# Self-attention stage: unrolled, with masked keys, DMA transposes and three score buffers

## The diff under test

- All 256 steps are unrolled on every engine, and numbered k.
- Keys are stored twice, once with the odd heads' rows at zero and once with the even ones' (KM), by VectorE when keys are rounded; a score product contracts over the 32 rows of a pair of heads, with unmasked queries. GpSimd's masking (QM) goes.
- SyncE issues a transposing DMA from RN to a new SBUF buffer (PF, four deep) for each step. TensorE's eight transposes go, and VectorE's move to bf16 reads PF in SBUF in place of PSUM, five heads behind its maximum (LAG).
- The PSUM that the transposes held becomes a third score buffer.
- The product of the reciprocal with 1/delta (the rounding factor) moves from GpSimd to VectorE.
- The output accumulators alternate by tile, and the output steps come later in the next tile. The negated maxima have four slots.

```diff
+LAG = 5
-        KT1 = kq16[:, DC * B * S:2 * DC * B * S].rearrange("p (k n) -> p k n", k=DC)
+        KM = [x.rearrange("p (k n) -> p k n", k=DC) for x in (kq16[:, DC * B * S:2 * DC * B * S], a2_all[:, SAB * S // 2:].bitcast(BF16))]
-        QM = et_all[:, 0:S].bitcast(BF16).rearrange("p (h q) -> p h q", h=H)
+        PF = a2_all[:, 0:SAB * S // 2].bitcast(F16).rearrange("p (i c q) -> p i c q", i=SAB, c=TB)
+        SC = [SP[:, 0:2, :], SP[:, 2:4, :], TP[:]]
...
# SyncE
+            for k in range(T * H):
+                i = k % SAB
+                sp.wait_ge(signal("sa_rn"), k + 1)
+                if k >= SAB:
+                    sp.wait_ge(signal("sa_pt"), k - SAB + 1)
+                sp.dma_start_transpose(PF[:, i], RN[:, i, :]).then_inc(signal(f"sa_tp{i}"), 16)
...
# GpSimd
+            def sa_round(k):
+                i = k % SAB
+                pool.wait_ge(signal("sa_fac"), k + 1)
+                if k >= SAB:
+                    pool.wait_ge(signal(f"sa_tp{i}"), k // SAB * 16)
-                g.tensor_tensor(rfac[:, i:i + 1], rrec[:, i:i + 1], inv[:, 3:4], ALU.mult)
-                g.drain()
                 g.tensor_scalar(RN[:, i, :], EX[:, i, :], rfac[:, i:i + 1], HROUND, ALU.mult, ALU.add).then_inc(signal("sa_rn"), 1)
-                    if h % 2 and not last:
-                        sa_mask(t + 1, h // 2)
...
# TensorE
+            def sa_scores(k):
+                t, h = divmod(k, H)
+                half, j, u = h // HH, h % HH // 2, h % 2
+                rows_of = slice(j * 2 * HD, (j + 1) * 2 * HD)
+                if k >= len(SC):
+                    pe.wait_ge(signal("sa_exp"), k - len(SC) + 1)
                 for c in range(2):
+                    at = t // TB * S + c * 512
+                    mm = pe.matmul(SC[k % len(SC)][:, c, :], QT1[rows_of, half, t * P:(t + 1) * P], KM[u][rows_of, half, at:at + 512],
+                                   start=True, stop=True)
                 mm.then_inc(signal("sa_sp"), 1)
...
+            for k in range(T * H + H):
+                if k < T * H:
+                    sa_scores(k)
+                if k >= H and k % H == LAG + 4:
+                    sa_out_transposes(k // H - 1)
+                if k >= H and k % H == LAG + 8:
+                    sa_out_projection(k // H - 1)
+                if LAG < k <= T * H + LAG:
+                    sa_values(k - LAG - 1)
...
# VectorE, rounding of keys
+                    if i == 1:
+                        v.tensor_scalar(dst, st, 127.0, parity[:, 0:1], ALU.min, ALU.mult)
+                        v.tensor_scalar(odd, st, 127.0, parity[:, 1:2], ALU.min, ALU.mult).then_inc(signal("a_q"), 1)
...
# VectorE, self-attention
+            def sa_factor(k):
+                i = k % SAB
+                dve.wait_ge(signal("sa_rec"), k + 1)
+                if k >= SAB:
+                    dve.wait_ge(signal("sa_rn"), k - SAB + 1)
+                v.tensor_tensor(rfac[:, i:i + 1], rrec[:, i:i + 1], inv[:, 3:4], ALU.mult).then_inc(signal("sa_fac"), 1)
+            def sa_evacuate(k):
+                dve.wait_ge(signal(f"sa_tp{k % SAB}"), (k // SAB + 1) * 16)
+                if k >= 2:
                     dve.wait_ge(signal("sa_pv"), k - 1)
-                v.tensor_scalar(PT[:, h % 2, :], TP16[h % 2], -HROUND, 255.0, ALU.add, ALU.min).then_inc(signal("sa_pt"), 1)
+                v.tensor_scalar(PT[:, k % 2, :], PF[:, k % SAB].rearrange("p c q -> p (c q)"), -HROUND, 255.0, ALU.add, ALU.min).then_inc(signal("sa_pt"), 1)
...
+            for k in range(T * H + H):
+                if k < T * H:
+                    sa_max(k)
+                if 1 <= k <= T * H:
+                    sa_reciprocal(k - 1)
+                if LAG <= k < T * H + LAG:
+                    sa_evacuate(k - LAG)
+                if 1 <= k <= T * H:
+                    sa_factor(k - 1)
+                if k >= H and k % H == LAG + 8:
+                    sa_residual(k // H - 1)
+                if k >= H and k % H == LAG + 9:
+                    statistics(k // H - 1, k % 2, 1)
```

More of the change, by code:

```diff
@@ L188, in program @@
         e_all = E[:].rearrange("p i n -> p (i n)")
+        PF = a2_all[:, 0:SAB * S // 2].bitcast(F16).rearrange("p (i c q) -> p i c q", i=SAB, c=TB)
         RN = e_all[:, 0:SAB * S // 2].bitcast(F16).rearrange("p (i n) -> p i n", i=SAB)
-        nmx = sb("nmx", [P, 2])
-        nms = sb("nms", [P, 2])
+        nmx = sb("nmx", [P, SAB])
+        nms = sb("nms", [P, SAB])
         rsum = sb("rsum", [P, SAB])
@@ L443, in _ @@
             powers(8, signal("mv0"), T, 2, mv[0][:, :, 1], 1.0, 1e-5, TB, T)
[L444 to L448, removed]
             def sa_bias(t):
                 g.tensor_tensor(row(X, t), row(X, t), rows["L3_xattn_a1_bo"][:], ALU.add).then_inc(signal("sa_b"), 1)
[L454 to L459, removed]
-                g.tensor_tensor(rfac[:, i:i + 1], rrec[:, i:i + 1], inv[:, 3:4], ALU.mult)
-                g.drain()
-                g.tensor_scalar(RN[:, i, :], EX[:, i, :], rfac[:, i:i + 1], HROUND, ALU.mult, ALU.add).then_inc(signal("sa_rn"), 1)
-            def sa_tile(t, last):
-                for h in range(H):
-                    sa_round(t, h)
-                    if h % 2 and not last:
-                        sa_mask(t + 1, h // 2)
-                    if h == 4:
-                        sa_bias(t)
-            pool.wait_ge(signal("a_q"), 6 * NCH)
[L474 to L479, removed]
+            def sa_round(k):
[3 more added lines that the diff above has]
+                    pool.wait_ge(signal(f"sa_tp{i}"), k // SAB * 16)
+                g.tensor_scalar(RN[:, i, :], EX[:, i, :], rfac[:, i:i + 1], HROUND, ALU.mult, ALU.add).then_inc(signal("sa_rn"), 1)
+            pool.wait_ge(signal("a_q"), 6 * NCH)
+            for k in range(T * H):
+                sa_round(k)
+                if k % H == 4:
+                    sa_bias(k // H)
             powers(9, signal("mv1"), T, 3, mv[1][:, :, 1], 1.0, 1e-5)
@@ L776, in sa_scores @@
                 for c in range(2):
-                    mm = pe.matmul(SP[:, 2 * (h % 2) + c, :], QM[:, h, :],
-                                   KT1[:, h // HH, b * S + c * 512:b * S + (c + 1) * 512], start=True, stop=True)
+                    at = t // TB * S + c * 512
+                    mm = pe.matmul(SC[k % len(SC)][:, c, :], QT1[rows_of, half, t * P:(t + 1) * P], KM[u][rows_of, half, at:at + 512],
+                                   start=True, stop=True)
                 mm.then_inc(signal("sa_sp"), 1)
[L781 to L785, removed]
-                for c in range(TB):
-                    mm = pe.transpose(TP16[h % 2][:, c * P:(c + 1) * P], RN[:, h % SAB, c * P:(c + 1) * P], ident16[:])
-                mm.then_inc(signal("sa_tp"), 1)
@@ L790, in sa_values @@
[L790 to L796, removed]
+            def sa_values(k):
+                t, h = divmod(k, H)
+                pe.wait_ge(signal("sa_pt"), k + 1)
+                if h == 0 and t >= 2:
+                    pe.wait_ge(signal("sa_x"), t - 1)
+                for c in range(TB):
+                    mm = pe.matmul(MP[:, t % 2, h * HD:(h + 1) * HD], PT[:, k % 2, c * P:(c + 1) * P],
+                                   V1[:, t // TB * TB + c, h * HD:(h + 1) * HD], start=c == 0, stop=c == TB - 1)
@@ L801, in sa_out_transposes @@
                 pe.wait_ge(signal("sa_on"), t + 1)
-                if not (isinstance(t, int) and t == 0):
-                    pe.wait_ge(signal("sa_x"), t)
                 for k in range(DC):
-                    mm = pe.transpose(MP[:, 1, k * P:(k + 1) * P], on[:, k * P:(k + 1) * P], ident[:])
+                    mm = pe.transpose(MP[:, t % 2, k * P:(k + 1) * P], on[:, k * P:(k + 1) * P], ident[:])
                 mm.then_inc(signal("sa_otp"), 1)
@@ L810, in sa_out_projection @@
                 for k in range(DC):
-                    mm = pe.matmul(MP[:, 1, 0:D], OT[:, k, :], W["L3_xattn_a1_wo"][:, k, :], start=k == 0, stop=k == DC - 1)
+                    mm = pe.matmul(MP[:, t % 2, 0:D], OT[:, k, :], W["L3_xattn_a1_wo"][:, k, :], start=k == 0, stop=k == DC - 1)
                 mm.then_inc(signal("sa_yp"), 1)
[L814 to L842, removed]
+            for k in range(T * H + H):
[7 more added lines that the diff above has]
+                    sa_values(k - LAG - 1)
             pe.wait_ge(signal("sa_x"), T)
@@ L1048, in _, with sa_exponentials @@
             act_chunks(qkv_chunk)
-            def sa_exponentials(t, h):
-                k = t * H + h
-                i = h % 2
+            def sa_exponentials(k):
+                i = k % SAB
                 act.wait_ge(signal("sa_max"), k + 1)
@@ L1054, in sa_exponentials @@
                 act.wait_ge(signal("sa_nms"), k + 1)
-                if not (isinstance(t, int) and k < SAB):
+                if k >= SAB:
                     act.wait_ge(signal("sa_rn"), k - SAB + 1)
-                s.activation(EX[:, h % SAB, :], SP[:, 2 * (h % 2):2 * (h % 2) + 2, :].rearrange("p a n -> p (a n)"), ACT.Exp,
```

(86 more changed lines are left out.)

## What the kernel has to compute

```python
def _fq(x, delta, zp, n_bits):
    xi = _round_ste(x / delta) + zp
    xq = jnp.clip(xi, 0.0, 2.0 ** n_bits - 1.0)
    return (xq - zp) * delta

def _attn(x, ctx, wq, wk, wv, wo, bo, dq, dk, dv, dw):
    q = (x @ wq).reshape(b, n, H, DH).transpose(0, 2, 1, 3)
    k = (ctx @ wk).reshape(b, m, H, DH).transpose(0, 2, 1, 3)
    v = (ctx @ wv).reshape(b, m, H, DH).transpose(0, 2, 1, 3)
    sim = jnp.einsum('bhid,bhjd->bhij', _fq(q, dq, 128.0, 8), _fq(k, dk, 128.0, 8)) * SCALE
    attn = jax.nn.softmax(sim, axis=-1)
    out = jnp.einsum('bhij,bhjd->bhid', _fq(attn, dw, 0.0, 8), _fq(v, dv, 128.0, 8))
    out = out.transpose(0, 2, 1, 3).reshape(b, n, D)
    return out @ wo + bo
```

## Where the time went without the edit

| | |
|---|---|
| median of 3 runs | 1329.39 us (1328.32 to 1331.77) |
| profiled execution | 1332.59 us, span 1330.9 us |
| busy over the span | PE 80%, PEld 55%, DVE 70%, ACT 57%, POOL 51% |
| mean granted TensorE clock | 0.931 |
| DMA over the span | 21.42 MB, mean 16 GB/s |
| chain that ended last, largest engines | PE 45%, DVE 25%, issue 15%, ACT 7% |
| its costliest line | L1339 (maximum of the scores), 10% |

### Profiler output for the unedited kernel

One profiled execution on the slowest core, in us unless ns is written; L12 is line 12 of the kernel. 1 busy time (PEld: TensorE's weight loads), 2 busy tenths in 40 slices (PEclk: granted clock), 3 DMA queues, 4 the chain that ended last, 5 costly groups with the idle time before them and its releaser, 6 DMA issues.

```text
span 1330.9 us, 27612 instructions
## 1 busy us (share of the span) xinstructions
PE 1061.3 (80%) x10055; PEld 734.1 (55%) x10055; DVE 930.4 (70%) x1430; ACT 757.4 (57%) x1432; POOL 675.3 (51%) x892
## 2 busy tenths in 40 slices
PE   4889858898999986776777676777775666799998
PEld 3677646677666653444555454554544444465565
DVE  2887847887222247999999999999996599622211
ACT  3666636666312246888887888888885465412110
POOL 3444545674000005888888888888885675300000
PEclk8899979999999998999898999999898597699999
DMA  5600001100000100000000000000000000000000
GB/s 159 176 19 6 6 19 49 65 1 2 1 1 0 64 0 1 2 0 0 0 0 0 0 1 1 0 0 0 0 0 0 1 1 1 1 0 16 16 16 16
DMA packets 28611, 21.42 MB, mean 16 GB/s; under 512 B 12731, under 2 KB 27005, under 8 KB 28285
## 3 DMA queue, kind: packets, MB, share of 16 engines
q1 hardware_dynamic: 28541, 20.43, 5.3%
HBM read 15.68 MB, written 4.19 MB: 15 GB/s over the span
## 4 chain that ended last, share of the span: by engine, by line
PE 45%; DVE 25%; issue 15%; ACT 7%; POOL 4%; POOLq 2%; SPq 2%; DVEq 1%; DMA 0%; ACTq 0%
DVE nmx L1339 10%; PE MP L707 8%; PE SP L858 8%; PE SP L777 5%; PE SP L728 4%; PE MP L652 4%; PE MP L596 3%; DVE sm L1204 3%; DVE mx L1188 3%; PE TP L632 2%; DVE ET L1351 2%; POOLq L461 2%; PE MP L666 2%; PE SP L613 2%; PE SP L756 2%
## 5 line engine op out<-in xcount | busy, mean ns | idle before, releaser
L1339 DVE TENSOR_REDUCE nmx<-SP 128x1 f32<-128x1024 f32 x256 | 311.8, 1218 | 14.0 <-PE SP L777 13.3
L1057 ACT ACTIVATE hT<-SP,nms,sim_scale 128x1024 f32<-128x1024 f32 x256 | 308.3, 1204 | 12.1
L462 POOL TENSOR_SCALAR E<-hT,rfac 128x1024 f16<-128x1024 f32 x256 | 287.3, 1122 | 43.4 <-issue 43.2
L777 PE MATMUL SP<-kq,ET 128*128 128x512 bf16 x512 | 166.6, 410 | 97.5 <-ACT hT L1057 93.3
L787 PEld LDWEIGHTS TP<-ident,E 128*128 128x128 f16 x2048 | 138.8, 103 | 100.6 <-POOL E L462 63.0
L787 PE MATMUL TP<-ident,E 128*128 128x128 f16 x2048 | 168.7, 229 | 17.7 <-POOL E L462 17.1
L1351 DVE TENSOR_SCALAR ET<-TP 128x1024 bf16<-128x1024 f16 x256 | 173.7, 679 | 1.7 <-PE TP L787 1.4
L1188 DVE TENSOR_REDUCE mx<-SP 128x16 f32<-128x1232 f32 x64 | 91.7, 1432 | 78.1 <-PE SP L613 49.1
L1053 ACT ACTIVATE nms<-nmx,sim_scale 128x1 f32<-128x1 f32 x256 | 75.4, 294 | 84.2 <-DVE nmx L1339 83.3
L795 PE MATMUL MP<-V,ET 128*128 128x16 bf16 x2048 | 90.8, 171 | 32.2 <-DVE ET L1351 16.3
L378 POOL TENSOR_TENSOR E<-E,rec 128x1232 f32<-128x1232 f32 x32 | 72.0, 2250 | 85.5 <-DVE rec L1209 68.3
(11 more groups left out here) (197 smaller groups left out, 1938.1 us busy)
## 6 DMA issues: line engine op xcount, KB each, us to landing
X<-in_x SPq DMA_DIRECT2D x4, 512.0 KB, 8.0
big<-in_L_xattn_W SPq DMA_DIRECT2D x2, 1024.0 KB, 11.1
scratch<-AT SPq DMA_DIRECT2D x4, 512.0 KB, 3.1
A<-scratch SPq DMA_DIRECT2D x2, 1024.0 KB, 5.3
big<-in_L_xattn_ff_w SPq DMA_DIRECT2D x1, 2048.0 KB, 8.7
out<-X SPq DMA_DIRECT2D x4, 512.0 KB, 2.9
w_L_xattn_ff_w<-in_L_xattn_ff_w SPq DMA_DIRECT2D x1, 1024.0 KB, 9.0
A<-in_L_xattn_Wk SPq DMA_DIRECT2D x3, 256.0 KB, 6.0
```

The lines of the kernel that those rows point to most:

```text
L462: g.tensor_scalar(RN[:, i, :], EX[:, i, :], rfac[:, i:i + 1], HROUND, ALU.mult, ALU.add).then_inc(signal("sa_rn"), 1)
L777: mm = pe.matmul(SP[:, 2 * (h % 2) + c, :], QM[:, h, :], KT1[:, h // HH, b * S + c * 512:b * S + (c + 1) * 512], start=True, stop=True)
L1057: s.activation(EX[:, h % SAB, :], SP[:, 2 * (h % 2):2 * (h % 2) + 2, :].rearrange("p a n -> p (a n)"), ACT.Exp, bias=nms[:, h % 2:h % 2 + ...
L1339: v.tensor_reduce(nmx[:, h % 2:h % 2 + 1], SP[:, 2 * (h % 2):2 * (h % 2) + 2, :].rearrange("p a n -> p (a n)"), AX, ALU.max, negate=True). ...
```

## A guess before measuring

The prediction took VectorE to bound the self-attention, at 2.04 us a head falling to about 1.89: 0.15 us over 256 heads is 38 us, other changes cancelling, so 1329 - 38 = 1291 us, range 1266 to 1540.

## Timing with the edit

Run time went down by 2.3%.

The changed kernel takes 1298.53 us (median of 4 runs, 1298.03 to 1299.64), the kernel before 1329.55 us beside it. The ratio is 0.9766, with a 95% interval of 0.9754 to 0.9779: 31.0 us less, where 38 were forecast.

A forecast was written before the change was run, and what follows sets the result against it.

The forecast's parts named there:

- VectorE is the limit: In the self-attention VectorE bounds the stage, busy 193.02 of 200 us, so removing TensorE's transposes pays only through VectorE.
- The move at 0.41 us: VectorE's move to bf16, reading f16 from SBUF in place of PSUM, falls from 0.679 to about 0.41 us.
- The rounding factor at 0.15 us: The rounding factor adds one small instruction to VectorE in each head, about 0.15 us.
- ScalarE's work stays below VectorE's: In the self-attention ScalarE's own work, 1.67 us a head, stays below VectorE's step.
- the 0.12 of the sum: VectorE's cost of a head goes from 2.04 to 1.92 us by the move and the rounding factor, before the shorter statistics.
- A head every 2.04 us before: In the kernel before, 230 maxima in 470 us make 2.04 us a head, filled by VectorE's three instructions.
- The shorter statistics at 0.03 us a head: Shorter statistics of unrolled tiles take VectorE's cost of a head from 1.92 to about 1.89 us.
- The masks, the second copy of the keys and the longer tail cancel: GpSimd's masks ahead of the first head go, the key copy and longer tail come; together taken as no change.
- The third score buffer takes away small waits only: In the self-attention the third score buffer removes waits that are small already, 9.8 us in all.
- The transposing DMAs keep pace: Each transposing DMA of 256 KB keeps up with 1.9 us a head, with some three heads of slack for latency.
- the feared case: Transposing DMAs go one behind another at 3.1 us each and the stage follows them: 1600 us; chance of slower 0.39.

## Looking back

### Why the prediction was right

The main cause of the gain is that VectorE, the limit of the stage, reads the transposed weights from SBUF in place of PSUM, since DMAs transpose them there. With score products over 128 rows in both, the kernel with DMA transposes and three score buffers took 1287.5 us and that with TensorE's transposes and two buffers 1323.7 us, 36.2 us more. In the latter VectorE is busy 198.27 of 200 us in steps of 1.86 us, its move taking 0.67 us, so a third buffer could have given it little (argued, not run). In the former the move takes 0.41 us and steps of 1.60 and 1.80 us alternate. The third buffer, for which the DMAs free the PSUM, is what keeps this gain: in the change as made, with two buffers in place of three, the kernel took 1360.9 us.

The 31 us are a sum of larger parts that partly cancel. By the ratios to the kernel before, times 1331.9 us, and with 2 to 5 us of uncertainty on each:

- unrolling alone: 0.9874, 17 us less (the granted clock rose from 0.93 to 1.00 with it, and no run tells the two apart);
- from there to full-row products without masks, the factor on VectorE and the output steps moved: 0.9928, 7 us more;
- from there to DMA transposes with the third buffer and the longer lag: 0.9663, 35 us less;
- from there to products over 32 rows, which is the change as made: 0.9766, 14 us more.

Point by point:

- "VectorE is the limit": right. It was busy 193 of 200 us before and 189 after, and taking the transposes off TensorE paid through it.
- The move at 0.41 us, estimated as a fixed part and half of the rest: right, 0.411 us in the median. No row priced the halving, so that it came out this close is in part luck. The mean is 0.447 us, because in 13 of the 16 tiles one move takes 0.99 us, beside a GpSimd addition. The step is then 2.37 us, where it is 2.13 us in the three tiles whose move began first, some 3 us in all. The Trainium skill (VectorE: DVE Perf Modes, The perf-mode tier table) has such an operation on 16-bit data in a faster tier from SBUF than from PSUM. The trace agrees: 0.411 against 0.679 us.
- The rounding factor at 0.15 us: the instruction takes 0.153 us, but neighbours overlap at their ends, so it lengthens a back-to-back step by 0.06 us only (1.86 against 1.80).
- ScalarE's work stays below VectorE's and so costs nothing: this step failed. ScalarE's own step, 1.59 us, does stay below the 1.85 us of the mean step, but the results that the two engines hand each other close a loop. VectorE's own step fell by 0.20 us, from 1.80 to 1.60, more than the 0.12 of the sum. Half of that came back: from a head's maximum over ScalarE's exponentials to its reciprocal it is 2.90 us, and 0.50 us more to the maximum two heads on, so two heads take 3.40 us and VectorE waits in every second step. The mean ordinary step fell by 0.10 us. With the rounding factor moved back to GpSimd two heads take 3.33 us, and the kernel 1294.3 us, only 4 us less.
- A head every 2.04 us before, filled by three instructions: misread. The stretch that was counted reached beyond the last maximum; from start to start a step is 1.98 us. The three instructions add up to 2.05 us, but overlap at their ends and take 1.80 back to back; the rest of the 1.98 lies in the longer steps of each tile. As the saving was worked out as a difference, the base of 2.04 did not move the forecast.
- The shorter statistics at 0.03 us a head, 8 us: mis-sized. Unrolling by itself brought 17 us (1314.8 us against 1331.9).
- The masks, the second copy of the keys and the longer tail cancel: they do within 2 us, but the sum left TensorE out. Its granted clock fell from 0.93 to 0.50, the 1.2 GHz level, and the output projection went from 1.03 to 2.07 us; scores queue behind it once in each tile, in a step of 2.82 us. With products over 128 rows that step is 1.93 or 2.33 us and the kernel takes 1287.5 us. The 32-row products therefore cost 11 us by the medians, 14 by the ratios.
- The third score buffer takes away small waits only: wrong. At half the clock the two score products of a head take 1.03 us in place of 0.60. With two buffers the kernel took 1360.9 us, slower than before the change.
- The transposing DMAs keep pace: right, but with little room. They land in 3.1 us, the time at which the feared case had them go one behind another to 1600 us, but they overlap. At a DMA share of 0.83 each costs 0.83 x 1.85 = 1.54 us of the engines' time, and SyncE 1.23 us to issue, against ordinary steps of 1.70 us in the mean.

So the mechanism was right, and that the time came out nearly in size is in part luck, by errors of either sign. Forecast too small were the saving on VectorE's own step (0.20 us where the sum had 0.12) and unrolling (17 us where it had 8). Left out were the loop through ScalarE (0.10 us a step, about 26 us over 256 heads by these numbers) and the clock (11 to 14 us).

### What to carry to other kernels

When an engine is the limit, ask what each of its operands costs to read from where it lies, and whether an idle engine or the DMA can put it where it is cheaper. Before counting the whole saving, work out the step of the next engine and the loop of results between the two: here the loop through a second engine only 0.2 us below took half of it. A reciprocal taken one head later would loosen that loop; no run tried it. After a change of TensorE's work, read the granted clock first, since products that were off the path can come onto it at half speed, and the buffers that hide them are then no luxury.

### What the runs showed of the hardware that was not expected

- The granted clock in the stage, between 700 and 900 us: 0.96 with 128-row score products and transposes on TensorE, 0.59 with 128 rows and no transposes, 0.52 with 32 rows and transposes although TensorE was busy 98% of the time, and 0.50 with 32 rows and none. A score product was no faster with fewer rows: at the 1.2 GHz level one took about 0.6 us over 32 rows and over 128 alike. With 128 rows the clock fell when the transposes left TensorE, with 32 rows it was low either way. How the two act together is left open.
- VectorE's move from SBUF is held up by a GpSimd operation that has just begun. The timeline of the kernel after, first GpSimd:

```profile
756.10 0.72 POOL L454 TENSOR_TENSOR X<-X,row_L_xattn_a_bo 128x256 f32<-128x256 f32 x1
```

and VectorE:

```profile
756.11 0.99 DVE L1318 TENSOR_SCALAR ET<-A 128x1024 bf16<-128x1024 f16 x1
```
